# Order of the transfer queue's step, one ring of transposed inputs, and written-out attention programs

**Trace summary.** The page is one execution under the profiler, slowest core; times in us unless marked ns, Lnnn a source line. Parts: engine busy times, 40 slices in busy tenths (PEclk is TensorE's granted clock), DMA queues, the critical chain, the costliest instruction groups (busy, mean ns, idle before and its releaser), DMA issues. The chain is left out here.

```text
span 944.9 us, 24670 instructions
## 1 busy us (share of the span) xinstructions
PE 839.3 (89%) x8322; PEld 592.8 (63%) x8322; DVE 642.0 (68%) x1300; ACT 626.0 (66%) x1093; POOL 317.0 (34%) x491
## 2 busy tenths in 40 slices
PE   1688998998989988889898995999999999999995
PEld 0455655565556555556555553688888888888883
DVE  3577676686766767667686863666667777767664
ACT  4066675675766766667676784677777777777773
POOL 8344454355544554445456562001000000000101
PEclk9999898899998999999999997999999999999998
DMA  4755554555545555455656511101111111111001
GB/s 128 169 132 143 118 136 119 116 141 125 132 115 115 144 124 127 115 125 136 135 133 154 119 54 41 34 23 35 34 33 34 44 44 33 34 43 33 23 23 45
DMA packets 107060, 85.34 MB, mean 90 GB/s; under 512 B 12832, under 2 KB 100000, under 8 KB 106976
## 3 DMA queue, kind: packets, MB, share of 16 engines
q1 hardware_dynamic: 106096, 81.25, 35.1%
q0 software_dynamic: 880, 2.88, 1.2%
HBM read 50.01 MB, written 33.55 MB: 88 GB/s over the span
## 5 line engine op out<-in xcount | busy, mean ns | idle before, releaser
L662 DVE TENSOR_REDUCE negmax<-ps_a 128x2 f32<-128x512 f32 x512 | 331.8, 684 | 123.2 <-PE ps_a L418 117.4
L591 ACT ACTIVATE probs<-ps_b 128x512 f32<-128x512 f32 x512 | 285.8, 599 | 104.2 <-PE ps_b L418 100.8
L403 PE MATMUL ps_a<-qk_stack 52*128 52x256 bf16 x1024 | 200.8, 287 | 73.5 <-issue 25.8
L411 PE MATMUL ps_b<-qk_stack 54*128 54x256 bf16 x1024 | 195.6, 282 | 0.7 <-ACT probs L591 0.7
L403 PEld LDWEIGHTS ps_a<-qk_stack 52*128 52x128 bf16 x1024 | 66.0, 97 | 148.5 <-issue 81.3
L418 PE MATMUL ps_a<-corner_sb,eye_sb 64*128 64x128 bf16 x1024 | 145.8, 225 | 0.0
L418 PE MATMUL ps_b<-corner_sb,eye_sb 64*128 64x128 bf16 x1024 | 142.8, 222 | 0.0
L461 PE MATMUL ps_o<-probs,v_aug 128*32 128x256 f32 x2048 | 141.9, 396 | 0.0
L926 ACT ACTIVATE gelu_f<-ps_r,sc 128x512 f32<-128x512 f32 x128 | 88.4, 691 | 79.0 <-PE ps_r L867 71.5
L1024 POOL TENSOR_SCALAR vareps_f<-meanvar_f 128x4 f32<-128x4 f32 x16 | 9.9, 617 | 332.0 <-DVE meanvar_f L1010 332.0
L418 PEld LDWEIGHTS ps_a<-corner_sb,eye_sb 64*128 64x128 bf16 x1024 | 101.6, 100 | 10.6
(11 more groups left out here) (101 smaller groups left out, 1477.1 us busy)
## 6 DMA issues: line engine op xcount, KB each, us to landing
qk_stack<-qk_scratch SPq DMA_DIRECT2D x64, 384.0 KB, 5.9
qk_scratch<-qk_sb SPq DMA_DIRECT2D x64, 192.0 KB, 2.2
qk_scratch<-qk_sb SPq DMA_DIRECT2D x64, 128.0 KB, 2.1
xT_sb<-in_xT SPq DMA_DIRECT2D x32, 128.0 KB, 2.1
qk_scratch<-qk_sb SPq DMA_DIRECT2D x64, 64.0 KB, 1.8
xv_sb<-in_xT SPq DMA_DIRECT2D x32, 128.0 KB, 2.3
qk_stack<-mrow SPq DMA_DIRECT2D x256, 2.0 KB
x_sb<-in_x SPq DMA_DIRECT2D x32, 128.0 KB, 2.3
```

Source lines behind the costliest of these rows:

```text
L403: pe.matmul(ps_a[a_bank(k)][:, qb * SEQ:(qb + 1) * SEQ], q_stack[i][rows_of, j, qb * P:(qb + 1) * P], k_stack[i][rows_of, j, :], start=(qb ...
L411: pe.matmul(ps_b[B_BANK[k]][:, kb * SEQ:(kb + 1) * SEQ], k_stack[i][rows_of, j, kb * P:(kb + 1) * P], q_stack[i][rows_of, j, :], start=(kb ...
L591: nc.scalar.activation(probs[:, h % HALF, :], ps_b[B_BANK[k]][:], ACT.Exp, scale=slope[h]).then_inc(exp_done, 1)
L662: nc.vector.tensor_reduce(negmax[:, h_a // HALF, h_a % GROUPS, h_a % HALF // GROUPS, :], ps_a[a_bank(k)][:].rearrange("p (b k) -> p b k", ...
```

**Timings so far.**

- time, median of 3 runs: 945.63 us (945.02 to 952.99)
- the profiled execution: 946.72 us, span 944.9 us, mean granted clock 0.964
- busy share of the span: PE 89%, DVE 68%, ACT 66%, POOL 34%
- 65 to 520 us (attention), in stretches of 65 us: PE 56.7 to 59.5 us, DVE 44.0 to 48.5, ACT 40.7 to 45.4, clock 0.89 to 0.98, DMA share 0.51 to 0.61
- 560 to 945 us (feed-forward): PE 360.7 of 385 us, clock 0.98
- issue to landing, median: stack read (384 KB each) 5.9 us; spills 2.2, 2.1, 1.8; xT 2.1; xv 2.3; x 2.3; x1 store 1.7
- issuing in one step from 306.44 us: six spills 3.05 us; store 0.36, xT 0.34, xv 0.97, x 0.39, with gaps from 309.49 to 313.21; four rows 2.73 us

**Reference program.**

```python
q, k, v = heads(x @ wq.T), heads(x @ wk.T), heads(x @ wv.T)
attn = einsum('bhqd,bhkd->bhqk', q, k) / sqrt(8)
attn = softmax(attn + slopes[h] * -abs(pos_k - pos_q))
x = layernorm(x + merge(einsum('bhqk,bhkd->bhqd', attn, v)) @ wo.T + bo)
h = silu(lin(x, w1)) * lin(x, w2)
h = gelu(lin(h, h1)); h = gelu(lin(h, h2))
out = layernorm(x + lin(h, w3))
```

**Patch.**

- SyncE's step takes the load of xT, the store of x1 and the load of x ahead of the spill, where they stood between the spill and the first half's rows.
- One ring of six `xT_sb` buffers serves q, k and v; the separate load of the same data into `xv_sb` is gone, and the reload waits for `v_done` in place of `qk_done`.
- The spill takes five transfers: the single slots of q and k are written by one.
- All four looped attention programs are written out; the waits against a register, and the increment of a semaphore behind each of them (`wait_apart`), are gone with the loop.

```diff
-SPILLS = (("q", slice(0, 3), (0, 1, 2)), ("q", slice(3, 5), (0, 1)), ("q", slice(5, 6), (0,)),
-          ("k", slice(0, 3), 0), ("k", slice(3, 5), 1), ("k", slice(5, 6), 2))
+SPILLS = 5
+XT_BUFS = 6
...
-        xT_sb = [sb(f"xT_sb{i}", [P, SEQ]) for i in range(2)]
-        xv_sb = [sb(f"xv_sb{i}", [P, SEQ]) for i in range(2)]
+        xT_sb = [sb(f"xT_sb{i}", [P, SEQ]) for i in range(XT_BUFS)]
...
             def spill(par):
 
-                for side, slots, part in SPILLS:
-                    n = "qk".index(side)
-                    dst = qk_dram[par, n].rearrange("r d h t -> (d h) r t")[:, slots, :]
-                    if isinstance(part, tuple):
-                        src = qk_sb[par][:, 0:len(part), n, :]
-                    else:
-                        src = qk_sb[par][:, part, n, :].unsqueeze(1).broadcast_to([P, slots.stop - slots.start, SEQ])
-                    sp.dma_start(dst, src).then_inc(spilled, DMA)
+                parts, terms = qk_sb[par], qk_dram[par].rearrange("n r d h t -> n (d h) r t")
+                for first, last in ((0, 3), (3, 5)):
+                    sp.dma_start(terms[0, :, first:last, :], parts[:, 0:last - first, 0, :]).then_inc(spilled, DMA)
+                for first, last, r in ((0, 3, 0), (3, 5, 1)):
+                    sp.dma_start(terms[1, :, first:last, :],
+                                 parts[:, r, 1, :].unsqueeze(1).broadcast_to([P, last - first, SEQ])).then_inc(spilled, DMA)
+                sp.dma_start(terms[:, :, 5, :].rearrange("n p t -> p n t"),
+                             parts.rearrange("p r n t -> p (r n) t")[:, 0:6:5, :]).then_inc(spilled, DMA)
...
                 if live(t, BATCH):
                     max_rows(t, s, 1)
+                if live(t + 5, BATCH):
+                    wait(sp, v_done, t)
+                    wait(sp, xT_landed, (t + 5) * DMA)
+                    sp.dma_start(xT_sb[(t + 5) % XT_BUFS][:], xT[t + 5]).then_inc(xT_landed, DMA)
+                if live(t - 3, BATCH):
+                    wait(sp, x1_done, t - 2)
+                    wait(sp, x1_stored, (t - 3) * DMA)
+                    sp.dma_start(x1_dram[t - 3], x1_sb[1 - par][:]).then_inc(x1_stored, DMA)
+                if live(t, BATCH):
+                    wait(sp, xb_done, t - 1)
+                    wait(sp, x_landed, t * DMA)
+                    sp.dma_start(x_sb[par][:], x[t].rearrange("(a p) d -> p a d", p=P)).then_inc(x_landed, DMA)
                 if live(t + 3, BATCH):
-                    wait_apart(sp, qk_split, t + 4, passed["sp"])
-                    wait_apart(sp, stacked, (t + 3) * GROUPS * DMA, passed["sp"])
+                    wait(sp, qk_split, t + 4)
+                    wait(sp, stacked, (t + 3) * GROUPS * DMA)
                     spill(1 - par)
-                if live(t - 3, BATCH):
-                    wait_apart(sp, x1_done, t - 2, passed["sp"])
-                    wait_apart(sp, x1_stored, (t - 3) * DMA, passed["sp"])
-                    sp.dma_start(x1_dram[t - 3], x1_sb[1 - par][:]).then_inc(x1_stored, DMA)
-                if live(t + 5, BATCH):
-                    wait_apart(sp, qk_done, t + 4, passed["sp"])
-                    wait_apart(sp, xT_landed, (t + 5) * DMA, passed["sp"])
-                    sp.dma_start(xT_sb[1 - par][:], xT[t + 5]).then_inc(xT_landed, DMA)
-                if live(t + 1, BATCH):
-                    wait_apart(sp, v_done, t, passed["sp"])
-                    wait_apart(sp, xv_landed, (t + 1) * DMA, passed["sp"])
-                    sp.dma_start(xv_sb[1 - par][:], xT[t + 1]).then_inc(xv_landed, DMA)
-                if live(t, BATCH):
-                    wait_apart(sp, xb_done, t - 1, passed["sp"])
-                    wait_apart(sp, x_landed, t * DMA, passed["sp"])
-                    sp.dma_start(x_sb[par][:], x[t].rearrange("(a p) d -> p a d", p=P)).then_inc(x_landed, DMA)
                 if live(t + 1, BATCH):
                     max_rows(t + 1, (s + 1) % STACKS, 0)
...
-            drive(sp, step, **STEPS)
+            for t in range(FIRST, LAST + 1):
+                step(t, t % STACKS)
...
-                wait(pe, xv_landed, (t + 1) * DMA)
+                wait(pe, xT_landed, (t + 1) * DMA)
...
-                        wait_apart(dve, scores_a, b_a * HEADS + h_a + 1, passed["dve"])
+                        wait(dve, scores_a, b_a * HEADS + h_a + 1)
```

More of the change, by code:

```diff
@@ L176, in __init__, with norm_x1 @@
         self.x1_done, self.x1_stored = sem("x1_done"), sem("x1_stored")
-def norm_x1(nc, pool, b, par, carried, passed):
+def norm_x1(nc, pool, b, par, carried):
     mv = carried.meanvar[par]
     vareps, rstd = carried.vareps, carried.rstd
-    wait_apart(pool, carried.stats_done, (b + 1) * BLK, passed)
+    wait(pool, carried.stats_done, (b + 1) * BLK)
     nc.gpsimd.tensor_scalar(vareps[:], mv[:, :, 1], EPS, None, ALU.add).then_inc(carried.eps_done, 1)
@@ L187, in norm_x1 @@
     wait(pool, carried.rstd_done, b + 1)
-    wait_apart(pool, carried.x1_stored, (b - 1) * DMA, passed)
+    wait(pool, carried.x1_stored, (b - 1) * DMA)
     for a in range(BLK):
@@ L253, in attention @@
         ps_m = ctx.enter_context(nc.psum_tensor("ps_m", [P, 512], F32))
-        passed = {e: sem(f"passed_{e}") for e in ("sp", "dve", "pool")}
         qk_const_landed = sem("qk_const_landed")
@@ L262, in attention @@
         v_laid = sem("v_laid")
-        xT_landed, xv_landed, x_landed = sem("xT_landed"), sem("xv_landed"), sem("x_landed")
+        xT_landed, x_landed = sem("xT_landed"), sem("x_landed")
         qk_done, qk_copied, qk_first, qk_left = sem("qk_done"), sem("qk_copied"), sem("qk_first"), sem("qk_left")
@@ L280, in attention @@
         raw_hi, lo_seen = sem("raw_hi"), sem("lo_seen")
-        STEPS = dict(first=-4, loop_from=4, loop_to=BATCH - 8, last=BATCH + 1, unroll=4)
-        FIRST = STEPS["first"]
+        FIRST, LAST = -4, BATCH + 1
         pieces = []
@@ L329, in max_rows @@
             def max_rows(b, i, hf):
-                wait_apart(sp, m_split, b * 2 + hf + 1, passed["sp"])
+                wait(sp, m_split, b * 2 + hf + 1)
                 for r in range(MPARTS):
@@ L365, in step @@
                 if live(t + 3, BATCH):
[L366 to L369, removed]
+                    wait(sp, spilled, (t + 4) * SPILLS * DMA)
+                    wait(sp, scores_b, t * HEADS)
+                    if t + 3 < STACKS:
                         sp.wait_ge(rows_laid[t + 3], 2)
                     stack((s + 3) % STACKS, 1 - par)
-                if isinstance(t, int) and t == BATCH - 1:
+                if t == BATCH - 1:
                     for i in range(4):
@@ L377, in step @@
                     load_chunk(sp, x1_dram, 0, carried.x_in, carried.xin_landed)
-                if isinstance(t, int) and t == BATCH:
+                if t == BATCH:
                     sp.wait_ge(carried.xT_done, 1)
                     load_chunk(sp, x1_dram, 1, carried.x_in, carried.xin_landed)
-            drive(sp, step, **STEPS)
+            for t in range(FIRST, LAST + 1):
+                step(t, t % STACKS)
             sp.wait_ge(x1_stored, (BATCH - 1) * DMA)
@@ L472, in turn_max, with project_v @@
                              id_sb[:]).then_inc(mT_done, 1)
-            def project_v(t, par):
+            def project_v(t):
                 if live(t + 3, BATCH):
@@ L478, in project_v @@
                     wait(pe, oT_copied, t - 1)
-                wait(pe, xv_landed, (t + 1) * DMA)
+                wait(pe, xT_landed, (t + 1) * DMA)
                 for tb in range(BLK):
-                    mm = pe.matmul(ps_m[:, SEQ + tb * D:SEQ + (tb + 1) * D], xv_sb[par][:, tb * P:(tb + 1) * P],
+                    mm = pe.matmul(ps_m[:, SEQ + tb * D:SEQ + (tb + 1) * D], xT_sb[t % XT_BUFS][:, tb * P:(tb + 1) * P],
                                    wv_sb[:], start=True, stop=True, skip_group_check=True)
@@ L509, in turn_norm, with project_qk @@
                 mm.then_inc(oT_done, 1)
-            def project_qk(t, par):
+            def project_qk(t):
                 wait(pe, xT_landed, (t + 5) * DMA)
@@ L518, in project_qk @@
                     wait(pe, qk_copied, t + 4)
-                if isinstance(t, int) and t == FIRST:
+                if t == FIRST:
                     pe.wait_ge(wq_scaled, 1)
                 for n, w in enumerate((wqs_sb, wk_sb)):
-                    mm = pe.matmul(ps_m[:, n * SEQ:(n + 1) * SEQ], w[:], xT_sb[par][:], start=True, stop=True,
+                    mm = pe.matmul(ps_m[:, n * SEQ:(n + 1) * SEQ], w[:], xT_sb[(t + 4) % XT_BUFS][:], start=True, stop=True,
                                    skip_group_check=True)
@@ L527, in step @@
                 par = s % 2
-                if isinstance(t, int) and t == FIRST + 2:
+                if t == FIRST + 2:
                     pe.wait_ge(const_landed, N_CONST * DMA)
                     pe.wait_ge(const_set, 2)
-                if isinstance(t, int) and t == BATCH:
+                if t == BATCH:
```

(45 more changed lines are left out.)

**Effect.** Change in run time: -7.1%.

| | before | after |
|---|---|---|
| time, median | 946.5 us (945.02 to 952.99) | 880.24 us (880.11 to 881.55) |
| ratio, 95% interval | | 0.9291 (0.9246 to 0.9335) |
| profiled execution: span, mean granted clock | 944.9 us, 0.964 | 878.3 us, 0.985 |
| attention's last matmul (on `has_lo`) | 577.8 us | 509.9 us |
| stack read to stack read, mean of steps 3 to 23 (looped before) | 17.14 us | 14.34 us |

The kernel is 66.3 us faster, all of it in attention: what follows attention takes 367.1 us before (944.9 - 577.8) and 368.4 us after. The periods are differences between the starts of `qk_stack<-qk_scratch` in the queue's timeline; for the looped steps (452.21 - 109.47) / 20 before and (388.14 - 101.29) / 20 after.

What follows compares the result with a forecast made beforehand. The prediction took attention to be bound by a ring through the transfer queue, 16.9 us a step, then by TensorE at 14.6 us. Twenty looped steps and twelve written-out ones save 46 + 8 = 54 us: 891 us, between 872 and 918.

Steps and rivals of the forecast that it cites:

- The ring leaves the critical path: Attention, SyncE's transfer queue: the ring falls from 16.9 us a step to 12.7 us and no longer sets the period.
- TensorE as the next limit: Attention: TensorE then sets the step, 15.7 us without its wait, 14.4 at full clock, 14.6 with small VectorE waits.
- The sum: Attention: twenty looped steps save 2.3 us each, twelve written-out ones about 0.7: 46 + 8 = 54 us.
- The loop's part: Attention's looped steps: writing the programs out alone is worth part of the gain, with a period of 15.2 us.
- The way to end slower: Attention's queue: store and loads stretch the stack read's landing, ring gains 6.1 us, loses 4.2; about 985 us; chance 0.03.
- Six buffers and five spills: Attention's queue: one of six spills less takes about 0.5 us out of the stretch from spill to stack read.

**Why the prediction was right, and which terms were off.**

**The cause.** The kernel before was bound by a ring through SyncE's transfer queue: spill, store and loads, rows of the maxima, stack read, and the next spill once the read had landed. Its queue spent 73.9 us (60 to 520 us) waiting for stack reads. TensorE stood at head 0 of nearly every step, sixteen times from 130 to 420 us, and went on 1.14 to 1.16 us behind the issuing of the rows each time. Each part of the change shortens this ring, and their gains do not add up, because TensorE's own step, 14.3 us against the ring's 17.1, is the floor for all. With nothing changed but store and loads put ahead of the spill, the kernel took 898.2 us against 945.6, a gain of 47.5. With everything changed but that order it took 897.2 us, a gain of 48.4. All together it takes 880.2 us, so the order is worth 47.5 us made first and 17 us made last. The loop's share comes through the same ring: with SyncE's program alone written out the kernel took 920.1 us, with the three others alone written out 947.6 us, each against 945.1. The new order with all four written out, still with six spills and the separate v input, gave 885.3 us. In the changed kernel TensorE is idle for 0.35 us in a step and its granted clock is 1.00 in the middle of attention, where it was 0.93.

**The ring leaves the critical path: right.** The prediction took the old ring at 16.9 us (one step; the mean is 17.14) and the new one at 12.7 us, below TensorE's need. In the changed kernel the queue waits for stack reads for 1.0 us in all (60 to 470 us), and for the engines 73.9 us. The stretch from spill to stack read was put at 5.6 us and is 6.2 us on average (5.4 to 7.4), as single transfers take 1 us and more longer to issue; the slack hid it. One reading was too kind: store and loads were to move into 7 us in which the queue waits for the read. In the step read, 2.7 of these go to issuing the second half's rows, and the queue stood free for 3.0 us (320.40 to 323.38). That is enough for three transfers at a written-out pace (1.8 us in the changed kernel), not for four with the loop's gaps: the kernel with the order alone changed stopped at a period of 15.29 us.

**TensorE as the next limit: right, its step too long by 0.26 us.** The prediction multiplied 15.7 us by the granted clock of 0.92 (14.4) and added 0.2 us of waits, 14.6 us. Measured are 14.34 us, 13.99 busy and 0.35 idle. The 15.7 us too came off one step; the mean step before held 15.20 us of busy time at a clock of 0.93, and the same working gives 14.1.

**The sum: mis-sized.** Predicted were 54 us, measured 66.3. The looped steps were to fall by 2.3 us each, 46 us in all, and fell by 2.80, 56 us: half of the 10 us missed lies in reading the old period off one step, half in the 14.6. The twelve steps already written out were to give about 0.7 us each, 8 us (15.2 less 14.6 is 0.6), and what is left for them, the start and the end is 10 us. Their old period was read off one step too, 15.2 us, where five of them average 15.49, and the four after the start went from 15.41 to 13.61 us, 1.8 us each. A period that scatters (14.8 to 16.4 us among these five) wants the mean of all steps, which the starts of one transfer give.

**The loop's part: also over-read from one step.** The prediction expected steps of 15.2 us from writing the programs out alone. The kernel with only that changed had steps of 15.93 us, and took 921.1 us.

**The way to end slower did not happen.** It was that store and loads, now beside the stack read, would stretch its landing by up to 6.1 us. The profile has 5.9 us from its issue to its landing before and 5.8 us after (medians). Others took a little longer: spills land in 2.5 us instead of 2.2 and 2.1, the store in 2.0 instead of 1.7, x in 2.6 instead of 2.3. None of these ends a wait of TensorE now: from 130 to 420 us its listed waits, 5.2 us, are for VectorE.

**Six buffers and five spills.** The prediction gave the spill 0.5 us of the ring. What the two edits, one spill less and one load less, are worth together depends on the ring: in the old order, programs written out, they bring 921.1 down to 897.2 us; in the new order 885.3 to 880.2 us, a difference whose intervals overlap.

**What to carry to other kernels.**

Follow the chain that closes on itself, through the transfer queue too: what the queue waits for, what it issues between that and the transfer an engine needs, and how long the last one takes to land. Put transfers that have no hurry where the queue stands waiting anyway, not between two that depend on each other; measured here at 47.5 us of 945.6 without removing a single transfer. Look first whether they fit there: what the queue issues in the meantime is not free time. A loop costs where its extra instructions lie on such a chain (SyncE, 25 us), and cost nothing on three engines that had slack. Gains on one chain do not add up: once it is off the critical path, shortening it further gives little (one spill and one load less: 24 us before that, about 5 us, not told from nothing, after it).

**What the runs showed of the hardware that had not been expected.**

- **Issuing adds up where landing overlaps.** One spill takes about 0.5 us to issue and 1.8 to 2.2 us to land, but six take 3.05 us to issue, one after the other, and four row transfers of 2 KB take 2.7 us, after which TensorE goes on 1.15 us later. With the order alone changed, a step of the queue of 14.8 us held 11.65 us of issuing. The Trainium skill ("DMA: Bandwidth & Descriptors", section "Issuing engines are not separate DMA queues") calls the sequencer's time to initiate a transfer usually small relative to the transfer. For one spill the trace agrees, 0.5 against about 2 us; for a group in one queue it does not, 3.05 us of issuing against 2.2.
- **The issue time scatters.** Six spills take 3.04 us, or up to 4.7 us. Between 109 and 460 us of the kernel with its programs written out, 9 of 22 such groups took over 0.4 us more than the shortest, on average 1.0 us; in the kernel before it was 7 of 21, with SyncE's program alone written out 6 of 22, and with store and loads ahead of the spill (loops kept) 16 of 24. The other transfers show single ones of 1 us more as well. In a ring each of them lengthens the step: all programs written out and SyncE's alone differ by 0.17 us a step in this extra, and by 0.19 us in the period (15.93 and 15.74). In the changed kernel the slack before the second half's rows takes them up. What causes them was not tested.
- **TensorE's clock fell with its waits, but not in proportion.** In the order of idle time from 130 to 420 us: 7.1 us idle, granted clock 1.00; 15.9 us, 0.99; 23.7 us, 0.99; 24.6 us, 0.97; 32.9 us, 0.93; 38.8 us, 0.96. None of these idle times was longer than 3.2 us at a stretch. The last two are of equal step (17.14 and 17.15 us), so the slower matmuls cost nothing there; they would where TensorE sets the step.
- **Loops on ScalarE, VectorE and GpSimd were free while the queue set the step.** Twenty steps of their waits against registers, with an increment behind some of them, written out: 947.6 us against 945.1. With store and loads ahead of the spill, writing out all four programs gave 12.9 us (898.2 to 885.3), and whose loop that was is open.
